# Transposes of a transformer block moved from TensorE to transposing DMA

## The diff under test

All TensorE transposes of xt, ot and gt are dropped, save xt of row 0 and the small p7 at the very end. Attention outputs go from DRAM to oT (now four slots), each 128x1024 tile by one transposing DMA; the next row's x goes from DRAM to xn_T in four transposing DMAs of 512x1024; a gathered tile goes from tok to xng_T by one transposing DMA from SBUF to SBUF. All are issued from SyncE. The xt transfers wait until row r-1's last v projection has read xn_T; the transfers to oT wait until the row's last f2 unit. The o units become ready one step later and not before four steps after the last f2, the first f1 unit not before nine steps after the first gather, and the next row's first projections not in the first four steps of the last pair.

```diff
 def first_projections(r):
-    units = [("xt", r, t) for t in range(16)]
-    return units + [(w, r, 0, n) for n in range(4) for w in ("q", "k", "v")]
+    return [(w, r, 0, n) for n in range(4) for w in ("q", "k", "v")]
...
 def out_projection(r, tiles):
...
+    return [("o", r, mt, n) for mt in tiles for n in range(2)]
...
 def feed_forward(r, ahead):
...
+    units = list(ahead)
     for ch in range(2):
         units += [("f1", r, ch, f) for f in range(32)]
         units += [("fl", r, ch, k) for k in range(4)]
...
+        units += [("f2", r, ch, s, i) for s in range(8) for i in range(4)]
     return units
...
-    def first_ffn(self, r):
-        return r * ROWSTEPS + (60 if r == 0 else 51)
+    def first_gather(self, r):
+        return self.rank_step(r, 15) + 7
...
-        if kind in ("ot", "o"):
-            return self.rows_stored(r, unit[2]) + (5 if r == self.R - 1 else 3)
+        if kind == "o":
+            return max(self.rows_stored(r, unit[2]) + (6 if r == self.R - 1 else 4), self.step["f2", r, 1, 7, 3] + 4)
...
-        if kind == "f1" and unit[2:] == (0, 0) and r > 0:
-            return self.step[("o", r - 1, 15, 1)] + 3
+        if kind == "f1" and unit[2:] == (0, 0):
+            return max(self.first_gather(r) + 9, self.step["o", r - 1, 15, 1] + 3 if r > 0 else 0)
...
-                free = bool(part) and (late or not (part[0][0] == "xt" and self.has(g, "xt")))
+                free = bool(part) and (l // 32 < 7 or l % 32 >= 4)
...
+        turned = []
+        for n in range(R * 8):
+            r, m = n // 8, n % 8
+            s = self.first_gather(r)
+            if n >= TOKSLOTS:
+                s = max(s, turned[n - TOKSLOTS] + 2)
+            put(pool, s, "gather", n)
+            free = step["f1", r, 0, 31] if m >= 4 else step["f1", r - 1, 1, 31] if r > 0 else 0
+            turned.append(max(s + 2, free))
+            put(sp, turned[n], "gt", n)
+
+        for n, (_, r, mt, _) in enumerate(self.out_tiles):
+            s = max(self.rows_stored(r, mt) + 1, step["f2", r, 1, 7, 3])
+            if n >= OTSLOTS:
+                s = max(s, step[("o",) + self.out_tiles[n - OTSLOTS][1:3] + (1,)])
+            put(sp, s, "outs", n)
+        for r in range(1, R):
+            for n in range(4):
+                put(sp, max(step["v", r - 1, PAIRS - 1, 3], self.ln_step(r, 4 * n + 3) + 5), "xt", r, n)
...
+            if kind == "outs":
                 n = t[1]
...
+                eng.dma_start_transpose(out=oT[:, n % OTSLOTS], in_=od[r % 2][mt * 128:(mt + 1) * 128, :]).then_inc(*OUTS[n % OTSLOTS].up(n, 16))
+            elif kind == "gt":
+                n = t[1]
+                r, m = n // NMS, n % NMS
+                eng.wait_ge(*GATH[n % TOKSLOTS].at(n))
+                if m >= 4:
+                    eng.wait_ge(*FILL.at(("f1", r, 0, 31)))
+                elif r > 0:
+                    eng.wait_ge(*FILL.at(("f1", r - 1, 1, 31)))
+                eng.dma_start_transpose(out=xng_T[:, :, m % 4 * 128:(m % 4 + 1) * 128], in_=tok[:, n % TOKSLOTS, :]).then_inc(*GTL[n % TOKSLOTS].up(n, 16))
+            elif kind == "xt":
+                r, n = t[1], t[2]
+                eng.wait_ge(*FILL.at(("v", r - 1, PAIRS - 1, 3)))
+                for k in range(2):
+                    eng.wait_ge(*XNST[k].at((r, 4 * n + 2 + k)))
+                eng.dma_start_transpose(out=xn_T[:, :, n * 512:(n + 1) * 512], in_=xnd[r % 2][n * 512:(n + 1) * 512, :]).then_inc(*XTL[n].up(r, 16))
```

More of the change, by code:

```diff
@@ L50 @@
 TOKSLOTS = 3
+OTSLOTS = 4
 WQSLOTS = 4
 RING = 4
-COST = {"q": 8, "k": 8, "v": 8, "o": 8, "f1": 8, "f2": 8, "ot": 2, "gt": 2, "xt": 2, "fl": 0, "p7": 1, "o7": 1}
+COST = {"q": 8, "k": 8, "v": 8, "o": 8, "f1": 8, "f2": 8, "xt": 2, "fl": 0, "p7": 1, "o7": 1}
 def row_projections(r, p):
@@ L130, in __init__ @@
         self.loads()
-    def first_ffn(self, r):
-        return r * ROWSTEPS + (60 if r == 0 else 51)
+    def first_gather(self, r):
+        return self.rank_step(r, 15) + 7
     def ready(self, unit):
         kind, r = unit[0], unit[1]
-        if kind in ("ot", "o"):
-            return self.rows_stored(r, unit[2]) + (5 if r == self.R - 1 else 3)
+        if kind == "o":
+            return max(self.rows_stored(r, unit[2]) + (6 if r == self.R - 1 else 4), self.step["f2", r, 1, 7, 3] + 4)
         if kind == "p7":
             return r * ROWSTEPS + 224 + 8 * (unit[2] + 1) + 1
-        if kind == "gt":
-            return self.first_ffn(r) if unit[2] < 4 else 0
         if kind == "fl":
             return self.step[("f1", r, unit[2], 31)] + 1 + unit[3]
-        if kind == "f1" and unit[2:] == (0, 0) and r > 0:
-            return self.step[("o", r - 1, 15, 1)] + 3
+        if kind == "f1" and unit[2:] == (0, 0):
+            return max(self.first_gather(r) + 9, self.step["o", r - 1, 15, 1] + 3 if r > 0 else 0)
         if kind == "f2":
@@ L156, in rows_stored @@
         return r * ROWSTEPS + 224 + 8 * (mt // 4 + 1)
-    def has(self, g, kind):
-        return any(u[0] == kind for u in self.fill[g])
     def place_row(self, r):
@@ L177, in place_row @@
             part = quota[l // 32]
-            whole = 12 * 8 + (32 if l // 32 == 7 else 0)
+            whole = 12 * 8
             credit += left / (ROWSTEPS - l)
@@ L184, in place_row @@
                 inside = head[0] == "f2" and head[4] > 0
-                able = bool(stream) and self.ready(head) <= g and not (head[0] == "gt" and self.has(g, "gt"))
-                free = bool(part) and (late or not (part[0][0] == "xt" and self.has(g, "xt")))
+                able = bool(stream) and self.ready(head) <= g
+                free = bool(part) and (l // 32 < 7 or l % 32 >= 4)
                 hurry = head[0] == "f1" and head[3] >= 24 and l % 32 < 20
@@ L190, in place_row @@
                     queue = stream
-                elif free and part[0][0] == "xt":
-                    queue = part
                 elif inside or able and hurry:
@@ L234, in banks @@
                 held = None
-        self.token_tiles = [u for u in self.order if u[0] in ("ot", "gt", "xt")]
-        self.token_index = {u: n for n, u in enumerate(self.token_tiles)}
+        self.out_tiles = [u for u in self.order if u[0] == "o" and u[3] == 0]
+        self.out_index = {u[1:3]: n for n, u in enumerate(self.out_tiles)}
     def ln_step(self, r, t):
@@ L346, in loads @@
         rank = {"pow": 0, "gather": 1, "scatter": 1, "oadd": 2, "oadd7": 3, "comb": 3, "cvw1": 4, "cvwq": 4, "cvw2": 4, "cvwo": 4, "base": 5,
-                "tok": 0, "w1": 1, "w2": 1, "wq": 1, "bv": 1, "wo": 1, "bo": 1, "x": 2, "ostage": 3, "scst": 2, "scld": 2, "combld": 2, "xnst": 4, "basest": 4}
+                "gt": 0, "outs": 2, "xt": 2, "w1": 1, "w2": 1, "wq": 1, "bv": 1, "wo": 1, "bo": 1, "x": 2, "ostage": 3, "scst": 2, "scld": 2, "combld": 2, "xnst": 4, "basest": 4}
         for tasks in sp + pool:
@@ L425, in _write_program @@
     BASE0, XN0 = signals("BASE0", 2), signal("XN0")
-    TOK, GATH = signals("TOK", TOKSLOTS), signals("GATH", TOKSLOTS)
+    GATH, OUTS, XTL = signals("GATH", TOKSLOTS), signals("OUTS", OTSLOTS), signals("XTL", 4)
+    GTL = signals("GTL", TOKSLOTS)
     WQ0, WQL, BVL = signals("WQ0", WQSLOTS), signals("WQL", WQSLOTS), signals("BVL", 2)
@@ L484, in _write_program @@
         bo_sb = es.enter_context(nc.sbuf_tensor("bo_sb", [128, D], F32))
-        oT = es.enter_context(nc.sbuf_tensor("oT", [128, 2, DT, 128], BF16))
+        oT = es.enter_context(nc.sbuf_tensor("oT", [128, OTSLOTS, DT, 128], BF16))
         ost = es.enter_context(nc.sbuf_tensor("ost", [128, 2, D], F32))
@@ L550, in emptied @@
         u = plan.turns[turn]
-        if u[0] == "ot" or u[0] == "xt" and u[1] == 0:
+        if u[0] == "xt":
             return ACT.at(("out of bank", turn))
@@ L568, in task @@
             kind = t[0]
-            if kind == "tok":
+            if kind == "outs":
                 n = t[1]
[L571 to L579, removed]
+                _, r, mt, _ = plan.out_tiles[n]
+                eng.wait_ge(*OSTG[mt // 4 % 2].at(plan.rows_stored(r, mt) // STEPS - 1))
+                eng.wait_ge(*FILL.at(("f2", r, 1, 7, 3)))
+                if n >= OTSLOTS:
+                    eng.wait_ge(*FILL.at(("o",) + plan.out_tiles[n - OTSLOTS][1:3] + (1,)))
+                eng.dma_start_transpose(out=oT[:, n % OTSLOTS], in_=od[r % 2][mt * 128:(mt + 1) * 128, :]).then_inc(*OUTS[n % OTSLOTS].up(n, 16))
[14 more added lines that the diff above has]
+                eng.dma_start_transpose(out=xn_T[:, :, n * 512:(n + 1) * 512], in_=xnd[r % 2][n * 512:(n + 1) * 512, :]).then_inc(*XTL[n].up(r, 16))
             elif kind == "w1":
@@ L622, in task @@
                 if k == 0 and r > 1:
-                    eng.wait_ge(*FILL.at(("gt", r - 2, NMS - 1)))
+                    for m in range(NMS - TOKSLOTS, NMS):
+                        n = (r - 2) * NMS + m
+                        eng.wait_ge(*GATH[n % TOKSLOTS].at(n))
```

(30 more changed lines are left out.)

## What the kernel has to compute

```python
# x: (32, 2048, 1024) f32; each core has four rows of 2048 tokens
xn = layernorm(x)
# attention, 16 heads of 64
q, k, v = (split_heads(xn @ w.T + b) for w, b in ((wq, bq), (wk, bk), (wv, bv)))
out = merge_heads(softmax(q @ k.T / 8) @ v)
attn = out @ wo.T + bo
# mixture of depths: the 1024 tokens of a row with the best router scores
top_scores, top_idx = top_k(xn @ w_router, 1024)
selected = take(xn, top_idx)
update = sigmoid(top_scores) * (gelu(selected @ W1 + b1) @ W2 + b2)
return x + attn + xn.at[top_idx].add(update)
```

## Baseline

| | before |
|---|---|
| median of three runs | 3314.48 us |
| profiled execution, its time | 3315.09 us |
| its span (slowest core) | 3313.2 us |
| spans of all cores | 3285.1 to 3313.2 us |
| granted TensorE clock, slowest core | 0.979 |
| TensorE (PE) busy | 3097.8 us, 93% |
| ScalarE (ACT) busy | 2328.7 us, 70% |
| VectorE (DVE) busy | 1678.0 us, 51% |
| GpSimd (POOL) busy | 373.3 us, 11% |
| chain that ended last | PE 80%, DVE 8%, DMA 5%, ACT 4%, issue 3% |
| DMA, mean rate | 121 GB/s |

### Profiler output for the unedited kernel

How to read it: one execution, slowest core, us unless ns; L and a number is a source line. 1 busy time by engine, 2 the same in 40 slices (tenths; PEclk the granted TensorE clock), 3 DMA queues, 4 the chain that set the end, 5 groups by cost and what they waited for, 6 DMA issues and landing times.

```text
span 3313.2 us, 95986 instructions; the slowest of 8 cores (3285.1 to 3313.2 us)
## 1 busy us (share of the span) xinstructions
PE 3097.8 (93%) x39184; PEld 1960.4 (59%) x39184; DVE 1678.0 (51%) x3076; ACT 2328.7 (70%) x2672; POOL 373.3 (11%) x377
## 2 busy tenths in 40 slices
PE   5778899999999999999999999998999999999987
PEld 3444476558655567656755557754865546756753
DVE  5666633772365773572256684376236464155122
ACT  5667665876676886786667786687667687688664
POOL 1331000100122000100022100010002200000011
PEclk9889899999999999999999999999999999999998
DMA  8689846533455344432355543352345432242257
GB/s 216 172 142 182 156 135 147 147 115 119 108 105 142 113 125 126 132 110 85 113 126 95 167 126 105 129 133 93 111 117 105 98 102 72 80 109 74 71 109 134
DMA packets 205651, 401.49 MB, mean 121 GB/s; under 512 B 90800, under 2 KB 94960, under 8 KB 195056
## 3 DMA queue, kind: packets, MB, share of 16 engines
q1 hardware_dynamic: 183328, 306.14, 29.8%
q0 software_dynamic: 21904, 89.21, 17.6%
HBM read 300.02 MB, written 146.64 MB: 135 GB/s over the span
## 4 chain that ended last, share of the span: by engine, by line
PE 80%; DVE 8%; DMA 5%; ACT 4%; issue 3%; POOL 0%; SPq 0%; POOLq 0%; DVEq 0%; ACTq 0%
PE ps_f L876 14%; PE ps_s L891 14%; PE ps_v L907 13%; PE ps_f L814 12%; PE ps_f L865 11%; PE ps_f L825 7%; PE ps_f L857 6%; ACT attn L937 3%; DMA xst<-x 2%; PE ps_t L836 2%; DVE gs L1124 1%; DVE gy L1134 1%; DVE bn L1018 1%; DVE h_sb L1119 1%; DMA tok<-xnd,idxu 1%
## 5 line engine op out<-in xcount | busy, mean ns | idle before, releaser
L937 ACT ACTIVATE attn<-ps_s 128x1024 bf16<-128x1024 f32 x2048 | 1981.0, 1025 | 863.3 <-PE ps_s L891 841.0
L907 PEld LDWEIGHTS ps_v<-v_sb,attn 128*128 128x128 bf16 x16384 | 624.1, 98 | 218.8 <-issue 97.9
L907 PE MATMUL ps_v<-v_sb,attn 128*128 128x65 bf16 x16384 | 676.9, 194 | 60.2 <-DVE ostg L1210 40.9
L891 PE MATMUL ps_s<-q_sb,k_sb 64*128 64x512 bf16 x4096 | 641.1, 385 | 45.1 <-ACT attn L937 36.1
L876 PEld LDWEIGHTS ps_f<-w_sb,h_sb 128*128 128x128 bf16 x8192 | 459.8, 98 | 84.3 <-issue 84.0
L876 PE MATMUL ps_f<-w_sb,h_sb 128*128 128x128 bf16 x8192 | 499.2, 219 | 0.5 <-issue 0.4
L865 PE MATMUL ps_f<-xng_T,w_sb 128*128 128x512 bf16 x2048 | 489.0, 383 | 5.3 <-DVE gy L1134 3.7
L814 PE MATMUL ps_f<-xn_T,wq_sb 128*128 128x512 bf16 x1984 | 477.0, 384 | 12.2 <-DVE q_sb L1160 10.9
L865 PEld LDWEIGHTS ps_f<-xng_T,w_sb 128*128 128x128 bf16 x2048 | 182.4, 98 | 292.5 <-issue 108.5
L814 PEld LDWEIGHTS ps_f<-xn_T,wq_sb 128*128 128x128 bf16 x1984 | 175.4, 98 | 291.5 <-issue 117.5
L1134 DVE TENSOR_SCALAR gy<-ps_f,hb 128x512 f32<-128x512 f32 x256 | 192.3, 751 | 169.6 <-PE ps_f L865 165.3
(11 more groups left out here) (97 smaller groups left out, 1740.1 us busy)
## 6 DMA issues: line engine op xcount, KB each, us to landing
w_sb<-w1d SPq DMA_DIRECT2D x256, 256.0 KB, 2.8
w_sb<-w2d SPq DMA_DIRECT2D x64, 1024.0 KB, 5.1
out<-ost POOLq DMA_DIRECT2D x64, 512.0 KB
xst<-x SPq DMA_DIRECT2D x48, 512.0 KB, 5.1
out<-xst SPq DMA_DIRECT2D x48, 512.0 KB, 4.5
wq_sb<-wqkvd SPq DMA_DIRECT2D x92, 256.0 KB, 3.5
tok<-od SPq DMA_DIRECT2D x64, 256.0 KB
od<-ostg SPq DMA_DIRECT2D x126, 128.0 KB
```

The source lines that it names most:

```text
L891: mm = eng.matmul(ps_s[i][:, par * 512:(par + 1) * 512], k_sb[64 * par:64 * par + 64, p % 2, kt * 128:(kt + 1) * 128], q_sb[64 * par:64 * ...
L907: mm = eng.matmul(ps_v[:, par, q * 65:(q + 1) * 65], attn[:, g % 2, i, par, q * 128:(q + 1) * 128], v_sb[:, p % 2, kt, par, 0:65], start=( ...
L937: eng.activation(attn[:, g % 2, i].rearrange("p a q -> p (a q)"), ps_s[i][:, :], AF.Exp, scale=0.125)._wait_ge(*SCORE.at((g, i))).then_inc ...
```

## Timing with the edit

New time over old: 1.0032, so close to no change.

The changed kernel takes 1.0032 times the time before, with a 95% interval of 1.0019 to 1.0046: it is slower by about 10 us. Five of its 13 executions took 3319.0 to 3326.2 us; in the other 8 one die ran at a lower clock, so the plain median, 3423.0 us against 3316.4 us of 13 executions before, is no measure of the change, and such dies are left out of every figure here.

The account below looks back on a forecast made before the run. TensorE was taken to bound the kernel, busy 3098 of 3313 us. 3314 less 110 (90.0 of transposes, 20.3 idle), plus 5 for row 0 and 15 for waits, gave 3224 us; predicted 3226, range 3190 to 3370.

Parts of the forecast that it names:

- The step that failed: Attention steps and filler units share TensorE's one order, so work taken out shortens it nearly one for one; 110 us together.
- a guessed 15 for new waits: Allowance of 15 us, called a guess, for waits on the new transposing transfers.
- The term of 90.0 us: TensorE time of the removed 144 tiles of 8 transposes each, 1,152 matmuls on tok: 90.0 us.
- all transfers replace loads: 108 transposing transfers added on SyncE's queue, with the same bytes as the loads that they replace.
- The second step that failed: An x block or output tile has at least four steps, some 13 us, so transfers up to twice as slow stay hidden.
- The 20.3 us of waits in front of the transposes: TensorE idle in front of the removed transposes, mostly for the gathers; 20.3 us counted as gained.
- The waits for gathers: Most of TensorE's 20.3 us idle in front of the transposes on tok, taken to go with them.
- The term for row 0: Row 0's first feed-forward unit may start at step 67 instead of 60; seven steps of 3.2 us cost about 5 us.
- The slow side that was named: Transposing x eight times as slow stalls three rows' first projections for 280 us, about 3485 us; slower by over 2%: 0.26.
- The likeliest case: Whole kernel at 3226 us; chance 0.54 for faster by over 2%.

## Looking back

### Why the prediction was wrong

**The step that failed: work taken out of TensorE's order was to shorten the order nearly one for one.** The sum was 3314 us less 90.0 us of transposing matmuls and 20.3 us of waits in front of them, plus 5 for a later start in row 0 and a guessed 15 for new waits: 3224 us. The kernel measured 1.0032 times the time before. In an execution of each, medians of eight cores, TensorE's busy time went from 3089 to 3035 us, but its idle time from 205 to 273 us. So 68 us came back as waiting. Another 16 us came back as slower matmuls, 12 of them in the first feed-forward matmuls and 5 in the output projection, the two groups that now wait (the cores' median granted clock went from 0.981 to 0.967; in row 1 of the slowest core the first 16 feed-forward matmuls took 5.67 us after their wait, 3.61 before the change).

**The term of 90.0 us was too large.** It adds up the transposes' spans in the profile, and a span reaches into that of the next matmul: eight transposes are given 0.62 us where the next matmul starts 0.46 us after them. Up to the next matmul's start they held TensorE for 68.8 us; the other 21 us could not be gained. 68.8 less 68 of waiting and 16 of slower matmuls is a loss of some 15 us, against the 12 us by which the median core became longer.

**The main cause of the measured outcome is that a row waits for a transfer chain at two places, that the change shortened neither chain, and that the removed transposes had been part of the work that covered them.** The two weigh about the same, 38 us and 36 to 42 us. The first is the start of the feed-forward. It needs the ranking's index, a gather, a free slot of three, and a transfer for each of four tiles; this transfer is new and comes on top of the gather, where the forecast had all transfers replace loads (409.72 MB moved, 401.49 before). Before, TensorE came from its last output-projection matmul to the first feed-forward matmul in 5.6 us, since transposes, output projections and projections of v filled the 30 us of the chain (in row 1 of the slowest core from 1035.77, the index, to 1065.74 us, the first feed-forward matmul). From index to first feed-forward matmul it took 29.7, 29.4 and 22.1 us in rows 1 to 3 before, and 32.7, 35.6 and 22.0 after (medians of the cores, worked out from the traces). After, the output projection ends 12 to 18 us earlier in the row, the planner leaves three to seven steps without filler, and TensorE then stands at the feed-forward's first unit: 27.6, 30.5 and 35.1 us from the last output-projection matmul to the first feed-forward matmul. That is 75 us more than before; another 15 us ahead of the first feed-forward matmul of row 0 are made up in the rest of that row. With every transposing transfer replaced by a plain copy, these stretches were still 26.8, 25.7 and 35.8 us, and the kernel gained only 1.0% over the one before: this part belongs to the plan and the chain, not to transposing. With the first half of the feed-forward reading data that were already there, so that it waited for no gather, without the plan's bound for it and with the x load first in the queue, the time fell to 0.9927 of the one before, with all transposing transfers in place. The x load alone did nothing here; how much is the chain and how much the plan's bound (nine steps after the first gather, which puts the first feed-forward unit of row 3 at step 59 where it had been at 56) is not shown.

**The second step that failed: four steps of lead, some 13 us, were to hide the new transfers, if these were up to twice as slow as plain ones.** For the twelve 1 MB transfers of x that held: they land in 8.5 us, 1.7 times the 5.1 us of a plain 1 MB load, and the projections on x waited 2.5 us in all. For the output tiles it did not. They are issued four in a row at a row's start, amid a 1 MB weight load, the 0.5 MB bias load and the 1 MB broadcast of the scores, and four of them held SyncE's queue for 17.10, 20.09 and 21.42 us in the three rows of the slowest core (7.6 to 22.7 us over all cores), where four plain copies took 2.90 us. TensorE stood still for 11 to 18 us at each of these rows' starts. With these 64 transfers made plain, and nothing else, the median core went from 3307.9 to 3265.9 us, 42 us (36 in the middle of all executions). Putting the scores' load ahead of them didn't help (3301.7 us): on the slowest core the output projection then waited for the tiles themselves, 40.2 us in all.

Both causes together, the freed feed-forward and plain output copies, gave 0.9802 of the time before, 79 us below the changed kernel on the median core (73 in the middle of all executions). Over the kernel before, 67 us were then gained (3295.6 less 3228.7, median cores), nearly all of the 68.8 us for which the transposes had held TensorE, and TensorE's idle time was 205 us (median of the cores), as before the change. So the work taken out did shorten the order nearly one for one once the waits behind it were gone; the idle time is made up of other waits than before, so the close match is in part chance. The 20.3 us of waits in front of the transposes were not gained: 19.3 us of waits for the feed-forward's first weight tiles stand there on the slowest core; in this kernel they can't be loaded earlier, since their place holds the output projection's weights until its last matmul.

**The waits for gathers were to go with the transposes.** The 15.2 us in front of the transposes went, and 40.4 us in front of the feed-forward's matmuls came: the wait moved to the next instruction that needs the tiles, and there it holds up attention too.

**The term for row 0 was wrong in size.** Five us were set for the later first feed-forward matmul; it came 15 us later (260.0 for 245.2; the plan moved it by four steps, from 63 to 67, and step 60 had been that of the first gathered tile's transposes), but the row's end came 8 us earlier, since the rest of the row got shorter by 23.

**The slow side that was named did not occur.** It had transposing transfers eight times as slow, x arriving late, and 3485 us. x was not late at all. The loss came from where the forecast had named no wait: the outputs and the first feed-forward matmul.

The range, 3190 to 3370 us, holds the result, but by its width: nothing in the sum led to a time near the old one. The likeliest case, 3226 us, and 0.54 for faster by over 2% did not come true.

### What to carry to other kernels

Before work is taken out of a saturated engine, look for the places in its order that end on a chain which the change doesn't shorten (an index, a gather, a slot, a load), and ask whether the removed work was covering it: there the gain can be nothing unless the chain is shortened or other work is put in its place. Price the removed work by the time up to the next instruction's start, not by the sum of its spans: here 68.8 us, not 90.0. A share of 93% busy over the span doesn't show these places; the time between two events on either side of each one does, taken in both traces. Here a transposing DMA that stayed hidden well ahead of its reader was not hidden when several went in a row at a stage's change, where the weight and bias loads of the next stage also went out.

### What the runs showed of the hardware

A transposing transfer isn't priced like a plain one of the same bytes. Packets under 512 B rose from 90,800 to 239,920, by 149,120; an estimate, 144 tiles of 256 KB in pieces of 256 B, gives 147,456. With the 64 output tiles copied plain there were 173,360, so 1,040 fewer for each tile. The DMA engines' share in 20 us near the start of row 1 was full, with less moved than with plain output copies on another core (the last three numbers are the granted clock, the DMA share and GB/s; the first row is of the changed kernel, the second of the one with plain outputs):

```profile
880.00:900.00 20.00, 4.23 (x50) 2.25 (x48) 0.00 (x0) 4.66 (x5) 0.00 (x0) 0.68 1.17 147
```

```profile
880.00:900.00 20.00, 17.32 (x172) 8.57 (x168) 13.67 (x30) 11.64 (x12) 3.89 (x4) 1.00 0.94 184
```

A single instruction of this kind held SyncE's queue for 1.22 us in the median and 11.25 us at most on the slowest core; a plain copy of the same tile held it for 0.32 us in the median and 2.16 us at most (one core of the kernel with plain outputs). So a burst also delays whatever stands behind it:

```profile
L564 SPq DMA_TRANSPOSE oT<-od x64: 1217/1224/11253, 867.1 to 3270.4; - x64
```

The Trainium skill, "DMA: Bandwidth & Descriptors", section "Latency and other measured facts", gives 261 GB/s for a transposing DMA in one kernel, with a non-contiguous middle dimension. No stretch here shows that: 1 MB in 8.5 us from issue to landing is 123 GB/s, and 1 MB in the 17.10 us for which four output tiles held the queue is 61 GB/s, each beside other transfers and with the start-up in it.

After the first stall TensorE's clock was at the lower level for a while: the granted clock was 0.50 from 902 to 907 us and 0.92 in the 5 us behind, and the eight matmuls that followed the stall took 3.57 us where eight at full clock take 1.90. A stall of 18.40 us thus cost at least 20.
